# A three-layer interaction tower: the last low part made inside the next body, fixed rows first, and weight-by-weight matmuls around the first layer 0

### Which function is being tuned?

```python
for idx, (W, b) in enumerate(params):            # 3 layers, 128 outputs each
    z = jnp.einsum('bhd,bkd,hks->bsd', x0, xk, W) + b[None, :, None]
    z = jax.nn.relu(z)
    if idx != n_layers - 1:
        half = z.shape[1] // 2
        xk = z[:, :half, :]
        direct.append(z[:, half:, :])
    else:
        direct.append(z)
logit = jnp.sum(jnp.concatenate(direct, axis=1), axis=-1)
...
h = jnp.maximum(jnp.concatenate([logit, dense_ctx], axis=1) @ W_top1 + b_top1, 0.0)
h = jnp.maximum(h @ W_top2 + b_top2, 0.0)
y = h @ W_top3
```

### What does the change do?

Four edits. (1) VectorE's low part of group 23 isn't made at the end of its body but in the next one, after the products of groups 0 and 1; in bodies written out for chunk -1 and the last one it stays at the end. In body 0 the first pairs of groups are multiplied one by one. (2) The six transfers of x_same of chunk 0 and the first part of x_rep are divided between the queues of SyncE and ScalarE, with x_same ahead; the last parts of x_rep are issued once the part of tiles 7 to 9 is there. (3) TensorE's early matmuls no longer wait for the weights; two fp32 matmuls of weights by weights run ahead of the first layer 0 and four behind it, into the bank of layer 2, whose first matmul overwrites it. (4) VectorE's weight work of layer 1 waits for the first gather.

```diff
--- before.py
+++ after.py
@@ -103,6 +103,7 @@
 PAIRED = [0,2]
 assert all(i % 2 == 0 and BODY[i][:1] == BODY[i + 1][:1] and BODY[i][3] == BODY[i + 1][3] for i in PAIRED)
 LOW_LAG = 2
+LATE = (LOW_DVE, STACKED)
 
 
 COUNTED = {
@@ -266,9 +267,9 @@
                 engine.dma_start(dst, src.unsqueeze(1).broadcast_to([n, COPIES, entries * D])) \
                     .then_inc(x0_written, 16)
 
-        def load_same(engine, c):
-
-            for p, n, row in ANCHORS:
+        def load_same(engine, c, runs=ANCHORS):
+
+            for p, n, row in runs:
                 src = x0_rows[bass.ds(c, 1), row:row + 1, 0:N]
                 src = bass.AP(src.tensor, src.offset, [[N, n], [1, N]])
                 engine.dma_start(x0_same[p:p + n, c % 2, :], src).then_inc(same_loaded, 16)
@@ -311,6 +312,7 @@
 
         block = ctx.enter_context(nc.Block())
         WRITES = 2
+        HELD = 5
 
         @block.sync
         def _(sp):
@@ -319,9 +321,13 @@
             sp.dma_start(w0b_sb, w0b).then_inc(w0_loaded, 16)
             write_x0(sp, 0)
             sp.wait_ge(x0_written, 16 * WRITES)
-            for part, loaded in zip(FIRST_PARTS, first_loaded):
+            load_same(sp, 0, ANCHORS[0::2])
+            load_replicated(sp, 0, 0, FIRST_PARTS[0], first_loaded[0])
+            for q in range(1, len(FIRST_PARTS)):
+                if q == HELD:
+                    sp.wait_ge(first_loaded[q - 2], 32)
                 for e in range(2):
-                    load_replicated(sp, 0, e, part, loaded)
+                    load_replicated(sp, 0, e, FIRST_PARTS[q], first_loaded[q])
             sp.wait_ge(x0_written, 16 * WRITES * 2)
             sp.wait_ge(same_loaded, 16 * len(ANCHORS))
             load_same(sp, 1)
@@ -387,11 +393,14 @@
 
         @block.vector
         def _(dve):
+            def paired(c, index):
+                return index in PAIRED and not (isinstance(c, int) and c == 0)
+
             def multiply(c, index):
 
 
                 layer, t, n, (p, *_), _ = BODY[index]
-                pair = index in PAIRED
+                pair = paired(c, index)
                 slots = products[0:p, index % RING, 0:n, :]
                 if pair:
                     n += BODY[index + 1][2]
@@ -419,6 +428,7 @@
                                         axis=AX.X, op=ALU.add).then_inc(logit2_ready, 1)
 
             def make_low(c, index):
+                index %= len(BODY)
                 if index in STACKS:
                     dve.wait_ge(stack_rounded, count("stacked", c, index))
                     at = STACKS.index(index)
@@ -434,42 +444,47 @@
                         dve.wait_ge(loaded, 32)
 
             def body(c, indices):
+
                 late = []
+                if not (isinstance(c, int) and c < 1):
+                    late = [(c - 1, i - len(BODY)) for i in range(len(BODY) - LOW_LAG, len(BODY))
+                            if BODY[i][4] in LATE]
                 for index in indices:
                     layer, t, n, _, kind = BODY[index]
                     if layer == 1:
                         if t == 0:
                             dve.wait_ge(xk0_ready, c + 1)
                         if isinstance(c, int) and c == 0:
-                            wait_first(t, 2 + 2 * (index in PAIRED))
+                            wait_first(t, n + 2 * (index in PAIRED))
                         elif t == PARTS[part_of(t)][0]:
                             dve.wait_ge(rep_loaded[part_of(t)], 32 * c)
                     if layer == 0:
                         if t == 0:
                             dve.wait_ge(same_loaded, 16 * len(ANCHORS) * (c + 2))
                         if isinstance(c, int) and c == -1:
-                            wait_first(t, 2)
+                            wait_first(t, n)
                         elif t == PARTS[part_of(t)][0]:
                             dve.wait_ge(rep_loaded[part_of(t)], 32 * (c + 1))
                     if layer == 2 and t == 0:
                         while late:
-                            make_low(c, late.pop(0))
+                            make_low(*late.pop(0))
                         dve.wait_ge(xk1_ready, c + 1)
-                    if index - 1 not in PAIRED:
+                    if not paired(c, index - 1):
                         wait_slot(dve, c, index)
-                        if index in PAIRED:
+                        if paired(c, index):
                             wait_slot(dve, c, index + 1)
                         multiply(c, index)
-                    if kind in (LOW_DVE, STACKED):
-                        late.append(index)
-                    while late and late[0] <= index - LOW_LAG:
-                        make_low(c, late.pop(0))
+                    if kind in LATE:
+                        late.append((c, index))
+                    while late and late[0][1] <= index - LOW_LAG:
+                        make_low(*late.pop(0))
                     if index == 8 and not (isinstance(c, int) and c == 0):
                         logits2(c - 1)
                     if index == N1 + N0 + 4:
                         logits01(c)
-                for index in late:
-                    make_low(c, index)
+                if isinstance(c, int) and c in (-1, C - 1):
+                    while late:
+                        make_low(*late.pop(0))
 
             everything = range(len(BODY))
 
@@ -480,6 +495,7 @@
             for n_taken, index in enumerate(WEIGHT_ORDER):
                 layer, t, n, (p, *_), kind = BODY[index]
                 if index == 0:
+                    dve.wait_ge(gather_done[0], 16 * GB)
                     dve.wait_ge(w1_loaded, 16)
                 if index == N1 + N0:
                     dve.wait_ge(w2_loaded, 16)
@@ -552,16 +568,23 @@
                         pe.wait_ge(direct2_ready, c)
                     contract(c, index)
 
+            def keep_busy(times):
+
+                for _ in range(times):
+                    nc.tensor.matmul(z[2][:, :], w_whole[:, 0, 0, :],
+                                     w_whole[:, 0:2, :, :].rearrange("p w t s -> p (w t s)"), start=True, stop=True)
+
             everything = range(len(BODY))
-            pe.wait_ge(w_copied, len(BODY))
-            pe.wait_ge(w_stack_made, len(STACKS))
-
             pe.wait_ge(early_loaded, 32)
             pe.wait_ge(x0_written, 16 * WRITES)
             for m in range(EARLY):
                 nc.tensor.matmul(z_hidden1[m][:, :], early_wt1d[:, m * 128:(m + 1) * 128], early_dense,
                                  start=True, stop=False)
+            pe.wait_ge(w_copied, len(BODY))
+            pe.wait_ge(w_stack_made, len(STACKS))
+            keep_busy(2)
             body(-1, LAYER0)
+            keep_busy(4)
             body(0, everything)
             with pe.Fori(1, C - 1) as c:
                 body(c, everything)
@@ -689,7 +712,8 @@
                                          w_sb[layer][0:p, t:t + n, :], ACT.Copy).then_inc(w_rounded, 1)
             act.wait_ge(biases_loaded, 16 * 7)
             act.wait_ge(x0_written, 16 * WRITES)
-            load_same(act, 0)
+            load_same(act, 0, ANCHORS[1::2])
+            load_replicated(act, 0, 1, FIRST_PARTS[0], first_loaded[0])
             for index in LAYER0:
                 if index in SPLIT:
                     round_high(-1, index)
```

### Where does the old version spend its time?

The page is one execution under the profiler, slowest core; times in us unless marked ns, Lnnn a source line. Parts: engine busy times, 40 slices in busy tenths (PEclk is TensorE's granted clock), DMA queues, the critical chain, the costliest instruction groups (busy, mean ns, idle before and its releaser), DMA issues.

```text
span 658.6 us, 7186 instructions
## 1 busy us (share of the span) xinstructions
PE 614.2 (93%) x1916; PEld 361.0 (55%) x1916; DVE 576.8 (88%) x507; ACT 283.8 (43%) x341; POOL 460.2 (70%) x277
## 2 busy tenths in 40 slices
PE   0459999999999999999999999999999999999998
PEld 0126555565656555565656555555656555555553
DVE  3358999999999999999999999999999999999660
ACT  2123554444444454444444454444444454444323
POOL 6518777786869778786869788786869788716240
PEclk9988999999999999999999999999999999999998
DMA  6899797967859394967859394967859494952000
GB/s 229 170 199 205 151 203 152 205 135 166 186 118 220 73 222 95 210 125 170 183 120 217 73 222 99 211 121 177 176 124 214 87 219 88 217 110 68 2 0 0
DMA packets 28511, 98.20 MB, mean 149 GB/s; under 512 B 8081, under 2 KB 17041, under 8 KB 20434
## 3 DMA queue, kind: packets, MB, share of 16 engines
q1 hardware_dynamic: 21267, 93.54, 64.7%
q0 software_dynamic: 5120, 1.32, 2.0%
q10 hardware_dynamic: 2111, 3.20, 1.5%
HBM read 94.20 MB, written 3.84 MB: 149 GB/s over the span
## 4 chain that ended last, share of the span: by engine, by line
PE 67%; POOL 12%; DVE 10%; ACT 4%; issue 3%; DMA 2%; DVEq 1%; SPq 1%; POOLq 0%; ACTq 0%
PE z L528 32%; PE z L539 11%; POOL low L309 11%; DVE products L406 9%; PE z L534 9%; PE z L536 8%; ACT high L639 3%; PE z L519 2%; POOL gathered L362 1%; DMA x_rep<-x_rows 1%; PE spare L573 1%; ACT xk L623 1%; DVE low L309 1%; PE z L597 1%; PE xk L597 1%
## 5 line engine op out<-in xcount | busy, mean ns | idle before, releaser
L406 DVE TENSOR_TENSOR products<-x_rep,xk 128x1024 f32<-128x1024 f32 (+1 forms) x288 | 366.4, 1330 | 22.8 <-ACT xk L623 13.2
L309 POOL TENSOR_TENSOR low<-products,high 128x1024 fp32r<-128x1024 f32 x112 | 264.8, 2392 | 126.5 <-ACT high L639 126.1
L528 PE MATMUL z<-products,w_whole 128*128 128x512 f32 x672 | 312.2, 597 | 0.0
L639 ACT ACTIVATE high<-products 128x1024 fp32r<-128x1024 f32 x176 | 184.3, 1056 | 236.9 <-DVE products L406 181.2
L362 POOL DMA_INDIRECT gathered<-in_tables,rows_sb x160 | 194.7, 1217 | 46.4 <-issue 44.3
L534 PE MATMUL z<-high,w_high 128*128 128x512 f32 x352 | 184.8, 525 | 10.0 <-ACT high L639 10.0
L528 PEld LDWEIGHTS z<-products,w_whole 128*128 128x128 f32 x672 | 128.4, 191 | 112.0 <-issue 98.1
L536 PE MATMUL z<-high,w_low 128*128 128x512 f32 x352 | 139.3, 396 | 0.0
L539 PE MATMUL z<-low,w_high 128*128 128x512 f32 x352 | 113.6, 404 | 10.5 <-POOL low L309 9.1
L309 DVE TENSOR_TENSOR low<-products,high 128x1024 fp32r<-128x1024 f32 x64 | 93.8, 1467 | 1.3 <-ACT high L639 1.3
L534 PEld LDWEIGHTS z<-high,w_high 128*128 128x128 f32 x352 | 66.8, 190 | 49.7 <-issue 25.8
(11 more groups left out here) (34 smaller groups left out, 101.8 us busy)
## 6 DMA issues: line engine op xcount, KB each, us to landing
x_rep<-x_rows SPq DMA_DIRECT2D x60, 768.0 KB, 15.3
x_rep<-x_rows SPq DMA_DIRECT2D x62, 512.0 KB, 8.2
x_rows<-gathered SPq DMA_DIRECT2D x15, 225.0 KB
x_rep<-x_rows SPq DMA_DIRECT2D x8, 384.0 KB, 13.5
x_rep<-in_w ACTq DMA_DIRECT2D x2, 1280.0 KB, 10.3
gathered<-in_tables,rows_sb POOLq DMA_INDIRECT x160
x_same<-x_rows SPq DMA_DIRECT2D x15, 90.0 KB
x_same<-x_rows SPq DMA_DIRECT2D x15, 78.0 KB
```

What stands on the lines that cost most here:

```text
L309: ops.tensor_tensor(low[0:p, slot, 0:n, :], products[0:p, index % RING, 0:n, :], high[0:p, slot, 0:n, :].bitcast(fp32), ALU.subtract).then ...
L406: nc.vector.tensor_tensor(slots, rep, row.unsqueeze(1).broadcast_to([p, n, N]), ALU.mult).then_inc(made, 1 + pair)
L528: mm = nc.tensor.matmul(out, w_whole[0:p, at, i, :], products[0:p, slot, i, :], start=(t + i == 0), stop=(t + i == tiles[layer] - 1))
L639: nc.scalar.activation(high[0:p, slot, 0:n, :], products[0:p, index % RING, 0:n, :], ACT.Copy).then_inc(rounded, 1)
```

### How long did it take before?

| What | Value |
|---|---|
| median of 3 runs (lowest, highest) | 659.96 us (659.53, 660.6) |
| profiled execution: own time, span | 660.37 us, 658.6 us |
| busy TensorE, VectorE, GpSimd, ScalarE | 614.2, 576.8, 460.2, 283.8 us |
| mean granted clock of TensorE | 0.992 |
| waits from 100 to 600 us: TensorE's low matmul for GpSimd's low part | 7.4 us in 13 waits, longest 0.7 |
| same stretch: VectorE's stacked low part for ScalarE's rounding | 9.9 us in 14 waits, longest 0.8 |
| same stretch: VectorE's products for TensorE | 9.0 us in 14 waits, longest 0.7 |
| granted clock from 40 to 45, 45 to 50, 50 to 55 us | 1.00, 0.61, 0.71 |

### Did it help?

Run time went down by 2.9%.

The changed kernel takes 641.12 us (median of 6 runs) against 660.15 us before, a ratio of 0.9713 with a 95% interval of 0.9699 to 0.9726. One run of the six was disturbed (1293.17 us) and the ratio leaves it out. The forecast was 648.5 us, 643 to 654: right in direction, and too small a gain.

The account below looks back on a forecast made before the run. The prediction took TensorE as the loop's limit, VectorE just behind, with VectorE's order of work delaying TensorE once a body. From 660 us it took 9 for the boundaries and 2.5 for the start: 648.5 us, range 643 to 654.

Parts of the forecast that it names:

- The mechanism: At a body's end: products start some 2.2 us earlier, the low part is made behind them, TensorE's 0.75 us idle goes.
- the 0.70 us that VectorE no longer waits: At a body's end: VectorE loses its 0.70 us wait for ScalarE's rounding.
- the boundary's term: Between bodies: TensorE's wait for GpSimd's low part goes, 0.57 to 0.75 us at 15 boundaries, 8.5 to 11 us.
- The start: Before the loop: fixed rows ahead in both queues bring products about 2.5 us earlier; 2.5 us counted in all.
- the added matmuls: Before body 0: they fall into TensorE's waits and spare it some slow clock, within the start's 2.5 us in all.
- the sum: Whole kernel: 660 - 9 - 2.5 = 648.5 us, from the body boundaries and the start.
- The warned-of way to end slower: At 15 boundaries: TensorE waits about 1 us for the late low part, the start gains nothing; about 668 us.

Follow-up runs that it names:

- the kernel with one more reduction: The changed kernel with one more 0.68 us reduction on VectorE in every body, into a tile that nothing reads: 646.27 us, ratio 0.9798.

### Why was the prediction right in direction and too small?

**The main cause** of the faster kernel is the stacked low part of a body's last group, which VectorE now makes behind the first products of the next body. Put into the kernel before by itself, that move gave 643.78 us against 659.9; taken out of the changed kernel, it left 657.65 us against 641.12. It shortens the time from one body's end to the next, over 15 body boundaries, from 37.11 to 36.03 us on average, 16.2 of the 19.4 us between the two traces.

**The mechanism was foreseen, with one part missing.** The prediction said that VectorE waited 0.70 us for ScalarE's rounding and then spent over a microsecond on the low part before it began the next body, so that TensorE waited for GpSimd's first low part; moved behind the first pair of products, the low part would still be in time for its own matmul. That is what the trace shows: both waits are gone in the loop, and the low part that VectorE finished at 332.59 us was needed at 335.16. Missing was that TensorE met GpSimd a second time; the 0.70 us that VectorE no longer waits were named, but given no worth. In the kernel before GpSimd made four low parts in a row, 9.43 us, and the third also came just too late. When the first products alone were shortened, by multiplying groups 0 and 1 one by one, the first wait went away, one of 0.67 us stood at the third low part, and the kernel took 659.1 us against 659.9. The move works because it brings all products of the boundary forward: the first pair by 2 us, through the order, and the next by 1.3 us, through 0.70 us less waiting and a low part of 0.69 us in place of 1.28.

**The step that failed is the size of the boundary's term.** The prediction took the idle time that rows name for what a wait costs, 0.57 to 0.75 us at each of 15 boundaries, and came to 8.5 to 11 us. A boundary gained 1.08 us on average, 16.2 us in all. At the boundary near 345 us of the kernel before, the row of the waiting matmul names 0.54 us idle. But from the last matmul of the body to the first fp32 matmul of the next it took 2.43 us, and 1.61 us in the changed kernel: 0.82 us. Another 0.21 us came at the third low part, where no row names idle time. Records of these matmuls last 0.39 us and follow each other every 0.23 us, so the first 0.16 us of a delay are hidden, and the pair that waited took 0.12 us longer itself. Counted by starts, the kernel before alone would have given it: on average 0.85 us over the 1.61 that the same matmuls take without a wait, and 0.21 us or a little more at the third low part, so some 16 us.

**The start was sized at 2.5 us; the traces differ by 1.5 us there, and the reason given was wrong.** The prediction gave it to the fixed rows ahead in both queues. The first product did start 2.5 us earlier (26.51 against 29.00 us), but with chunk 0's transfers issued as before the kernel took 641.08 us, the same. It also said that the added matmuls spare slow clock before body 0. They saved nothing there: in the first layer 0 the granted clock of the changed kernel was 0.70 from 30 to 35 us and 0.62 from 35 to 40, and the layer's ten whole matmuls took 6.45 us against 6.13 before. What they changed is the beginning of body 0: from 45 to 50 us the granted clock was 1.00, against 0.61 in the kernel before and 0.56 with the added matmuls left out. Without them the kernel took 642.98 us, against 641.08 for the one that has them and ran on the same chip. How much of the start's gain is theirs isn't shown, since starts differ by up to 2 us from one execution to another: the first product came at 29.00 us in the kernel before and at 30.93 us in the one with the move alone, whose code is the same up to there. The early multiplication of single groups in body 0, the weight work behind the gather and when the first gather happens to end were not separated from them. By whole times all edits but the moved low part are worth 2.2 us (657.65 with the low part put back, against 659.9) to 2.7 us (641.12, against 643.78 with the move alone), start and end together. That this is near 2.5 us is luck.

**The end was not in the sum at all.** From the last body's end to the end of the span it took 15.95 us before and 14.24 us after, and the granted clock differs there. Below are 5 us of that stretch in the kernel before and then in the changed one: the busy time of TensorE's matmuls and weight loads, VectorE, ScalarE and GpSimd, then the granted clock (0.68 and 1.00), the transfers' share and GB/s.

```profile
645.00:650.00 5.00, 4.89 (x13) 2.25 (x13) 0.00 (x0) 2.42 (x4) 0.00 (x0) 0.68 0.00 0
```

```profile
627.00:632.00 5.00, 4.89 (x17) 2.64 (x18) 0.00 (x0) 2.42 (x4) 0.00 (x0) 1.00 0.00 0
```

Just before, TensorE stands still for 0.7 us for a reduction, in both kernels, and does small matmuls (32 columns) on either side of it. The clock fell there in the profiled execution of the kernel before and in those of four experiments (15.8 to 15.95 us to the end of the span). It stayed in the changed kernel and in those with the low part put back or the old transfers (14.2 us). All three of the latter have the added matmuls, but so has the kernel with one more reduction, where it fell. What decides it stays open, and so does how much of the 19.0 us between the medians is the end's. The mean granted clock was 0.992 in the profiled executions where it fell and 0.995 where it stayed. In 22 executions of the kernel before beside the experiments it was 0.995 in 8 and 0.992 in 14, and the 8 are under 0.4 us shorter on average (659.6 against 659.9 us).

The warned-of way to end slower, that the low part would come too late behind the pair and TensorE wait about 1 us for it, did not happen. Its 668 us doesn't follow from its terms either: 15 us more than 660 are 675, and 666.5 if the wait of 0.57 us goes at the same time. One stacked matmul of the changed kernel did wait for its low part, 0.9 us at its weight load in body 0, but it is the one of group 9, which was not moved.

### What carries over to other kernels?

Where one engine's small late task delays the first work of the next iteration, count what the whole stream behind it gains, over every consumer that is nearly late, and not only the first wait: here 0.82 us at the first and 0.21 us at another. Measure a wait of TensorE by the starts of its matmuls around it, against the same place without a wait: idle time named in a row leaves out the overlap of matmul records (0.54 us named, 0.82 us lost). Before transfers are reordered so that the first input comes sooner, look at when the last one that the stage needs arrives: here the first product came 2.56 us earlier and the last of the stage 0.7 us.

### What did the hardware show that was not expected?

VectorE's subtraction for the stacked low part (two operands in SBUF) was held up by GpSimd's work, and its products were not. In the kernel before, that low part started by its record at 339.52 and took 1.28 us, while GpSimd's low part ran from 337.87 to 340.25; it ended 0.55 us behind it. The one at 302.35 took 1.49 us and also ended 0.55 us behind GpSimd's (300.92 to 303.29). In the changed kernel, where GpSimd stands still at that time, it takes 0.69 us. Seven products in a row took 10.14 us, at the usual 1.1 to 1.2 us for two tiles, though GpSimd made four low parts in a row from 344.35 on.

```profile
337.87 2.38 POOL L309 TENSOR_TENSOR low<-products,high 128x1024 fp32r<-128x1024 f32 x1
...
340.83 10.14 DVE L406 TENSOR_TENSOR products<-x_rep,xk 128x2048 f32<-128x2048 f32 x7
```

The Trainium skill, "SBUF — State Buffer", section "Who interferes with whom", says that a VectorE instruction with two SBUF inputs contends with a GpSimd instruction that reads SBUF. The same page's section "Summary: rules for kernel authors" says that the second to issue blocks until the first is done. The trace agrees for the subtractions (0.69 us becomes 1.28). For the products, which also have two SBUF inputs, one of them repeated, the trace doesn't agree: they show no delay. No run here separates what makes the difference. Moving the low part took it out of that meeting with GpSimd: 0.59 us of VectorE's time at that boundary, and 0.80 us at the one from which the prediction counted 1.49 us as plain work.
